# A graph-attention layer with an int8 product on one core: the int8 weights are fetched once and quantized in pairs by GpSimd, VectorE and ScalarE, the weight ring gets a sixth slot, and the end of the kernel is split anew

**Profile.** One profiled execution on the slowest core, in us unless ns is written; L12 is line 12 of the kernel. 1 busy time (PEld: TensorE's weight loads), 2 busy tenths in 40 slices (PEclk: granted clock), 3 DMA queues, 4 the chain that ended last, 5 costly groups with the idle time before them and its releaser, 6 DMA issues.

```text
span 196.1 us, 3313 instructions
## 1 busy us (share of the span) xinstructions
PE 179.1 (91%) x1341; PEld 161.4 (82%) x1342; DVE 137.1 (70%) x250; ACT 96.5 (49%) x170; POOL 12.8 (7%) x28
## 2 busy tenths in 40 slices
PE   7799999999999984889999979999994989999993
PEld 7698988988999862679997669999993667899663
DVE  4779726999700796967456997541858859899874
ACT  3385113693021674001517695763799849892000
POOL 3000000002020101021100011100000000000002
PEclk9999999999999999799999999999999699999999
DMA  5999999999999999999999999999988656400002
GB/s 123 353 410 419 324 381 361 373 334 423 375 355 392 360 419 416 426 388 359 323 347 303 358 380 419 352 370 421 383 286 331 234 216 246 185 0 3 0 0 80
DMA packets 10066, 59.96 MB, mean 306 GB/s; under 512 B 1762, under 2 KB 2146, under 8 KB 3394
## 3 DMA queue, kind: packets, MB, share of 16 engines
q1 hardware_dynamic: 7700, 48.08, 63.8%
q0 software_dynamic: 1600, 9.96, 14.8%
q10 hardware_dynamic: 752, 1.71, 3.2%
HBM read 58.96 MB, written 0.40 MB: 303 GB/s over the span
## 4 chain that ended last, share of the span: by engine, by line
PE 49%; DMA 27%; DVE 11%; ACT 8%; issue 4%; SPq 0%; ACTq 0%; DVEq 0%
PE bank L887 20%; DMA ring<-weights 9%; PE bank L903 7%; PE bank L905 6%; PE bank L904 6%; DMA rhs_stage<-rhs 5%; DMA rhs_scales<-rsc 5%; DMA rhs_stage<-rhs_cols 5%; DVE w_lo L515 4%; DMA rinv<-rhs_scales 3%; PE bank L1105 3%; DVE rhs_stage L616 2%; ACT rhs_q L352 2%; ACT rhs_stage L350 2%; ACT kvz L430 1%
## 5 line engine op out<-in xcount | busy, mean ns | idle before, releaser
L515 DVE TENSOR_TENSOR w_lo<-ring,w_hi 128x1024 fp32r<-128x1024 f32 (+2 forms) x41 | 47.1, 1192 | 16.6 <-ACT w_hi L344 16.3
L344 ACT ACTIVATE w_hi<-ring 128x1024 fp32r<-128x1024 f32 (+2 forms) x41 | 40.1, 1033 | 15.4 <-DMA ring<-weights 11.6
L887 PEld LDWEIGHTS bank<-xnT,ring 128*128 128x128 f32 x384 | 43.4, 192 | 2.3 <-issue 1.3
L887 PE MATMUL bank<-xnT,ring 128*128 128x96 f32 x384 | 44.4, 276 | 0.8 <-DMA ring<-weights 0.8
L903 PE MATMUL bank<-w_hi,y_parts 128*128 128x512 f32 x48 | 20.1, 419 | 6.3 <-DVE w_lo L515 6.2
L903 PE MATMUL bank<-w_hi,v_parts 128*128 128x256 f32 (+1 forms) x48 | 16.6, 347 | 3.6 <-DVE v_parts L757 2.7
L905 PE MATMUL bank<-w_hi,y_parts 128*128 128x512 f32 x48 | 19.5, 406 | 0.0
L904 PE MATMUL bank<-w_lo,y_parts 128*128 128x512 f32 x48 | 19.3, 402 | 0.0
L903 PEld LDWEIGHTS bank<-w_hi,y_parts 128*128 128x128 f32 x48 | 9.3, 194 | 9.8 <-DVE w_lo L515 8.2
L905 PE MATMUL bank<-w_hi,v_parts 128*128 128x256 f32 (+1 forms) x48 | 16.0, 333 | 0.0
L904 PE MATMUL bank<-w_lo,v_parts 128*128 128x256 f32 (+1 forms) x48 | 15.8, 329 | 0.0
(11 more groups left out here) (189 smaller groups left out, 235.5 us busy)
## 6 DMA issues: line engine op xcount, KB each, us to landing
ring<-weights SPq DMA_DIRECT2D x44, 1024.0 KB, 9.2
rhs_stage<-rhs_cols POOLq DMA_DIRECT2D x4, 1024.0 KB, 9.5
rhs_stage<-rhs POOLq DMA_DIRECT2D x4, 1024.0 KB, 9.0
ring<-weights SPq DMA_DIRECT2D x2, 512.0 KB, 6.7
x_rows<-row_vectors POOLq DMA_DIRECT2D x2, 384.0 KB, 11.9
rinv<-rhs_scales ACTq DMA_DIRECT2D x1, 512.0 KB, 6.8
x_rows<-x_in SPq DMA_DIRECT2D x2, 192.0 KB, 2.6
rhs_stage<-row_vectors ACTq DMA_DIRECT2D x1, 384.0 KB, 8.3
```

The source lines that it names most:

```text
L344: A.activation(w_hi[:, u % PART_BUFS, cs], unit(u)[:, cs], ACT.Copy).then_inc(ev("w_high"), 1)
L515: V.tensor_tensor(w_lo[:, u % PART_BUFS, cs], unit(u)[:, cs], w_hi[:, u % PART_BUFS, cs], ALU.subtract).then_inc(ev("w_low"), 1)
L887: ins = T.matmul(tiles(banks[j // TPB])[:, j % TPB, :], slot(w, q)[:, ((j % 2) * KT + k) * P:((j % 2) * KT + k + 1) * P], src[:, k, :], st ...
```

**Timings so far.**

- time, median of 3 (range): 198.56 us (197.87 to 201.85)
- time of the profiled execution: 197.87 us
- its span: 196.1 us
- PE / PEld busy: 91% / 82%
- DVE / ACT / POOL busy: 70% / 49% / 7%
- granted clock, mean: 0.983
- DMA: 59.96 MB, mean 306 GB/s

**Computes.**

```python
xn = layernorm(x)
# graph attention: six 1024x1024 products, masked softmax over 96 nodes, 16 heads
q, k, v = xn @ wq.T + bq, xn @ wk.T + bk, xn @ wv.T + bv
q2, k2, v2 = q @ wiq.T + biq, k @ wik.T + bik, v @ wiv.T + biv
gnn = softmax(q2 @ k2.T / 8 + mask(src, dst, edge_type)) @ v2 @ wo.T + bo     # by head
# mixer: linear attention with elu + 1 features, then a small GELU network
mq, mk, mv = split(layernorm(xn) * g1 + be1 @ qkv_w + qkv_b)
y1 = xn + linear_attention(mq, mk, mv) @ out_w + out_b
x1 = x + gnn + y1 + gelu(layernorm_g2_be2(y1) @ w1 + b1) @ w2 + b2
# int8 product
lhs = layernorm(x1)
lhs_scale = max(absmax(lhs, axis=1), 1e-12) / 127
rhs_scale = max(absmax(rhs, axis=0), 1e-12) / 127          # one for each column of rhs
q_lhs, q_rhs = clip(round(lhs / lhs_scale)), clip(round(rhs / rhs_scale))
out = x1 + (q_lhs @ q_rhs) * lhs_scale * rhs_scale
```

**Patch.**

- `rhs` is laid out with the eight values of a column in one partition next to each other and fetched once, by the queue of the weights: blocks 0 and 1 at the start, 2 and 3 in the middle. `rhs_cols` is gone, and so is the way of the scales through HBM.
- The maximum of a column: VectorE reduces the eight values of a partition (`max_rhs`), GpSimd's `partition_all_reduce` reduces over the partitions, VectorE makes scale and reciprocal (`scale_columns`).
- Scaling and clipping (`scale_rhs`, `clip_rhs`) go from VectorE to GpSimd; ScalarE still rounds, now with a reordering write.
- Blocks 0 and 1 are handled about the `mk` and `mq` stages, 2 and 3 about `mv` to `k2`. `max_rhs(0)` and `max_rhs(1)` stand between the second and third group of duplicate searches.
- The ring has six slots (`v_parts` now shares memory with `y_parts`).
- At the end: the left half of `q_rows` is rounded by ScalarE, the right by VectorE; the warm-up has 20 matmuls in place of 24; the last output quarter is made in two parts of 128 columns, GpSimd adds the first three quarters, and the last is stored from ScalarE's queue.

```diff
-RING = 5
+RING = 6
-TAIL_WARM = 24
+TAIL_WARM = 20
+FFN_PARTS = ((6, 0, 0, QUARTER), (7, 1, 0, QUARTER), (2, 2, 0, QUARTER), (3, 3, 0, P), (0, 3, P, P))
-        v_parts = sb("v_parts", [P, KT, 2, P], F32R)
+        v_parts = y_parts
...
         @block.sync
+            def load_rhs(c):
+                if c >= 2:
+                    sp.wait_ge(ev("rhs_rounded"), c - 1)
+                sp.dma_start(rhs_stage[:, c % 2, :], rhs[c]).then_inc(ev(f"rhs_full{c % 2}"), 16)
...
             for s in range(2, RING):
                 sp.dma_start(ring[:, s, :], weights[s]).then_inc(ev(f"slot_full{s}"), 16)
+                if s == 3:
+                    load_rhs(0)
+            load_rhs(1)
...
                 sp.dma_start(ring[:, c % RING, :], weights[c]).then_inc(ev(f"slot_full{c % RING}"), 16)
+                if c == FIRST["q2"]:
+                    load_rhs(2)
+                if c == FIRST["q2"] + 2:
+                    load_rhs(3)
...
         @block.gpsimd
+            def max_partitions(c):
+                pool.wait_ge(ev("rhs_pmax"), c + 1)
+                t = ramax[:, c % 2, :]
+                pool.partition_all_reduce(t, t, P, bass.bass_isa.ReduceOp.max).then_inc(ev("rhs_amax"), 1)
+            def scale_rhs(c):
+                pool.wait_ge(ev("rhs_inv"), c + 1)
+                st = rhs_stage[:, c % 2, :].rearrange("p (n k) -> p n k", k=KT)
+                pool.tensor_tensor(st, st, rinv[:, c % 2, :].unsqueeze(2).to_broadcast([P, QUARTER, KT]), ALU.mult)\
+                    .then_inc(ev("rhs_scaled"), 1)
+            def clip_rhs(c):
+                pool.wait_ge(ev("rhs_rounded"), c + 1)
+                pool.tensor_scalar(rhs_q[:, c, :], rhs_q[:, c, :], INT8_MAX, -INT8_MAX, ALU.min, ALU.max)\
+                    .then_inc(ev("rhs_clipped"), 1)
...
+            max_partitions(0)
+            max_partitions(1)
             pool.dma_start(base_rows[:, :], row_vectors[2], accum_op=ALU.add).then_inc(ev("base"), 16)
+            scale_rhs(0)
+            scale_rhs(1)
             pool.wait_ge(ev("mk_feat"), 1)
             pool.memset(kv_ext, 0.0).then_inc(ev("kv_zero"), 1)
...
+            clip_rhs(0)
+            clip_rhs(1)
+            max_partitions(2)
+            max_partitions(3)
+            scale_rhs(2)
+            scale_rhs(3)
...
         @block.scalar
             high_weights(8, 10)
+            act.wait_ge(ev("edge_ps"), 1)
+            round_rhs(0)
             act.wait_ge(ev("chunk_done"), chunk_count("mq", 1))
             add_bias((0, 1), 0, mqT, "mqb", "mqT")
-            high_weights(10, 14)
+            high_weights(10, 12)
+            round_rhs(1)
+            high_weights(12, 14)
...
-            act.wait_ge(ev("scales_stored"), 16)
-            act.dma_start(rinv[:, :], rhs_scales[1:2, :].to_broadcast([P, D])).then_inc(ev("rinv_rows"), 16)
-            high_weights(18, 20)
+            high_weights(18, 22)
...
+            act.wait_ge(ev("lq"), 4)
+            A.activation(xl_rows[:, 0:HALF], xl_rows[:, 0:HALF], ACT.Copy, bias=ROUND).then_inc(ev("lq_magic_a"), 1)
+            act.wait_ge(ev("lq_magic_a"), 1)
+            A.activation(q_rows[:, 0:HALF], xl_rows[:, 0:HALF], ACT.Copy, bias=-ROUND).then_inc(ev("q_rows_a"), 1)
...
         @block.vector
-            for r in range(3):
-                duplicates(r)
-
+            duplicates(0)
+            duplicates(1)
+            max_rhs(0)
+            max_rhs(1)
+            duplicates(2)
...
-            low_weights(0, 8)
+            low_weights(0, 6)
+            scale_columns(0)
+            scale_columns(1)
+            low_weights(6, 8)
...
             low_weights(16, 22)
-            scale_rhs(0)
+            scale_columns(2)
+            scale_columns(3)
             low_weights(22, 24)
-            scale_rhs(1)
...
-            scale_rhs(2)
-            clip_rhs(1)
-            scale_rhs(3)
-            clip_rhs(2)
```

More of the change, by code:

```diff
@@ L43 @@
 PIECES = tuple((b, c * QUARTER, QUARTER) for c, b in enumerate((2, 3, 0, 1)))
-FFN_BANKS = (6, 7, 2, 3)
 Y_BANKS = (7, 4)
@@ L83, with build @@
 NCOLS = COL_B1 + 1
-def build(nc, x, weights, rhs, rhs_cols, cols, row_vectors, edge_cols, edge_rows, etw, out):
+def build(nc, x, weights, rhs, cols, row_vectors, edge_cols, edge_rows, etw, out):
     with ExitStack() as ctx:
@@ L153, in build @@
         lscale = sb("lscale", [N, 4])
[L154 to L158, removed]
+        ramax = sb("ramax", [P, 2, QUARTER])
+        rinv = sb("rinv", [P, 2, QUARTER])
+        rscale = sb("rscale", [P, D])
         q8T = sb("q8T", [P, KT, N], BF16)
@@ L171, in build @@
         y1_rows = kf_rows
-        mvb_rows = rscale[:, :]
+        mkb_rows, mvb_rows = (rhs_q[0:N, c, :].bitcast(F32) for c in (2, 3))
         ediag, far, esum, ecodef, absent, mtmp, ecode_bits = (yT[0:N, i, :] for i in range(7))
@@ L184, in build @@
         src_hot = late[:, E // 2:E // 2 + EC * N // 2].bitcast(BF16).rearrange("p (c n) -> p c n", c=EC)
-        dst_val = rhs_stage[:, 0, 0:EC * N // 2].bitcast(BF16).rearrange("p (c n) -> p c n", c=EC)
-        mkb_rows = rhs_stage[0:N, 1, 0:D]
+        dst_val = rhs_q[:, :, :].rearrange("p a b -> p (a b)")[:, 0:EC * N].rearrange("p (c n) -> p c n", c=EC)
         base_rows, ln2_rows, ln2T = x_rows, xn_rows, yT
@@ L251, in _ @@
                 sp.dma_start(ring[:, c % RING, :], weights[c]).then_inc(ev(f"slot_full{c % RING}"), 16)
-            for c in range(4):
+                if c == FIRST["q2"]:
+                    load_rhs(2)
+                if c == FIRST["q2"] + 2:
+                    load_rhs(3)
+            for c in range(3):
                 cs = slice(c * QUARTER, (c + 1) * QUARTER)
[L254 to L257, removed]
+                sp.wait_ge(ev("out_ready_pool"), c + 1)
                 sp.dma_start(out[:, cs], x1_rows[:, cs]).then_inc(ev("out_stored"), 16)
@@ L285, in _ @@
             pool.dma_start(xn_rows[:, :], row_vectors[4], accum_op=ALU.add).then_inc(ev("xn_outb"), 16)
-            pool.wait_ge(ev("kf_rows"), 2)
-            pool.dma_start(rhs_stage[:, 1, :], rhs_cols[1]).then_inc(ev("rhs_full1"), 16)
+            max_partitions(0)
+            max_partitions(1)
             pool.dma_start(base_rows[:, :], row_vectors[2], accum_op=ALU.add).then_inc(ev("base"), 16)
+            scale_rhs(0)
+            scale_rhs(1)
             pool.wait_ge(ev("mk_feat"), 1)
             pool.memset(kv_ext, 0.0).then_inc(ev("kv_zero"), 1)
[L291 to L296, removed]
             pool.wait_ge(ev("base"), 16)
             pool.dma_start(base_rows[:, :], row_vectors[3], accum_op=ALU.add).then_inc(ev("base"), 16)
-            pool.wait_ge(ev("rhs_rounded"), 1)
-            pool.dma_start(rhs_stage[:, 0, :], rhs[2]).then_inc(ev("rhs_full0"), 16)
+            clip_rhs(0)
[4 more added lines that the diff above has]
+            scale_rhs(3)
             pool.wait_ge(ev("y1_rows"), 2)
@@ L305, in _ @@
             pool.dma_start(base_rows[:, :], y1_rows[:, :], accum_op=ALU.add).then_inc(ev("base"), 16)
-            pool.wait_ge(ev("rhs_rounded"), 2)
-            pool.dma_start(rhs_stage[:, 1, :], rhs[3]).then_inc(ev("rhs_full1"), 16)
-            for c in range(2):
+            clip_rhs(2)
+            clip_rhs(3)
+            for c in range(3):
                 cs = slice(c * QUARTER, (c + 1) * QUARTER)
@@ L351, in round_rhs @@
                 act.wait_ge(ev("rhs_magic"), c + 1)
-                A.activation(rhs_q[:, c, :], st, ACT.Copy, bias=-ROUND).then_inc(ev("rhs_rounded"), 1)
+                A.activation(rhs_q[:, c, :].rearrange("p (k n) -> p k n", k=KT), st.rearrange("p (n k) -> p k n", k=KT),
+                             ACT.Copy, bias=-ROUND).then_inc(ev("rhs_rounded"), 1)
             deviation(0)
@@ L368, in _ @@
             act.wait_ge(ev("lnT"), 2)
-            act.wait_ge(ev("padding"), 2)
+            act.wait_ge(ev("padding"), 1)
             A.activation(ln_parts[:, :, 0, 0:N], lnT[:, :, :], ACT.Copy).then_inc(ev("ln_high"), 1)
@@ L372, in _ @@
             add_bias((2, 3), 0, qT, "bq", "qT")
+            act.wait_ge(ev("keyrow"), 1)
             act.dma_start(mkb_rows, row_vectors[0]).then_inc(ev("mk_bias_loaded"), 16)
@@ L407, in _ @@
                 A.activation(y_parts[:, TPB * h:TPB * (h + 1), 0, 0:N], tiles(Y_BANKS[h]), ACT.Copy).then_inc(ev("y_high"), 1)
-            act.wait_ge(ev("scales_stored"), 16)
-            act.dma_start(rinv[:, :], rhs_scales[1:2, :].to_broadcast([P, D])).then_inc(ev("rinv_rows"), 16)
-            high_weights(18, 20)
+            high_weights(18, 22)
             act.wait_ge(ev("chunk_done"), chunk_count("q2", 3))
             add_bias((0, 1), 1, q2T, "biq", "q2T")
[L413 to L416, removed]
+            high_weights(22, 24)
+            round_rhs(2)
             deviation(2)
             A.activation(warm[:, 3:4], eps[:, :], ACT.Exp).then_inc(ev("warm"), 1)
-            round_rhs(1)
             act.wait_ge(ev("chunk_done"), chunk_count("k2", 1))
             add_bias((0, 1), 0, k2T, "bik", "k2T")
```

(78 more changed lines are left out.)

5 lines of the change are left out of this document (removed).

**Outcome.** The edit cost 6.9% of the run time.

The kernel became slower: 213.15 us (median of 12 runs, 210.96 to 214.75) against 200.86 us for the kernel before on the same chips (197.73 to 205.23), a ratio of 1.069, interval 1.063 to 1.075. The forecast was 193.0 us, 189 to 200, from a time before of 198.56 us, so a ratio of about 0.97. The ratios compare only the fast executions of both kernels, as a few of each took longer, while medians and ranges hold all of them. The profiled execution has a span of 210.7 us at a mean clock of 0.951, against 196.1 us and 0.983.

What follows compares the result with a forecast made beforehand. TensorE was taken to bound the kernel, with its idle time and the clock lost after it to be won. Gains of 11 us minus 5.5 us of costs saved 5.5 us: 193.0 us, 8 in 10 between 189.0 and 200.0.

Steps and rivals of the forecast that it cites:

- 4 us, plus 1.5 us of clock, against the change in mk: In mk: two column maxima of 2.28 us ahead of product and first w_lo start mk some 4 us later; idle costs 1.5.
- the gap of mv: TensorE's idle and clock loss in mv, laid to late weights; less DMA and a sixth slot win 6 of 7.5 us.
- the gap of v2: TensorE's loss from the last rhs block on; earlier load and scaling off VectorE win 4 of 5.3 us.
- the tail: End of kernel: ScalarE rounding the first half, the split last quarter and fewer warm-ups give 1 us.
- the partition reduction as the danger: GpSimd's reductions for blocks 0 and 1, unmeasured: up to 7 us each free; 15 us was the strongest slower case.
- The way to the slower side: A 15 us reduction delays VectorE before mk's last two units; TensorE waits some 14 us more, half not won back: 203 us.
- 5.6 us by estimate: GpSimd's product for a block of 2048, estimated from 0.7 us for 256 columns; GpSimd was said to have room.

**Why the prediction was wrong.**

The main cause: the work on rhs blocks 0 and 1 was put into the program order of VectorE and ScalarE just where TensorE waits for what these two make of the weights of mk and mv. With both parts of that work left out, the changed kernel took 0.989 of the time before in place of 1.069. With only VectorE's and GpSimd's part left out it took 1.022, with only ScalarE's part left out 1.022 too. The intervals are 0.01 to 0.02 wide on each side, so the split between the two is rough, while the whole is not.

Point by point:

- **The forecast set 4 us, plus 1.5 us of clock, against the change in mk. This is the term that failed.** The next product, mq, began 15.3 us later (66.97 against 51.67), and VectorE's last subtraction for mk ended about 17 us later. The forecast had the maxima right (4.47 us for two, 3.2 of them felt), but the sum held nothing else: 4.5 us of late start, 4.0 us of scales and reciprocals and 5.5 us beside GpSimd were missing. VectorE's scales and reciprocals were taken for free: a reciprocal of 128x256 takes 1.75 us, both blocks together 4.0 us, and they stand ahead of the last two subtractions (`w_lo`).
- **It did not see that GpSimd's product holds VectorE.** The last two `w_lo` took 7.82 us beside GpSimd's scaling and 2.29 us when GpSimd was made to wait for them: 5.5 us. The Trainium skill, "GPSIMD Engine Reference", section "Specifications", says that GpSimd's SBUF interfaces are shared with VectorE and that instructions with two SBUF inputs or in a two-port mode contend. The trace agrees for the subtractions, which have two SBUF inputs and were held. Two mask operations with one input were held too (3.79 us in place of 0.20); whether they ran in a two-port mode, no run shows. A reciprocal beside the same product kept its 1.75 us.
- **It left the early loads out of the sum.** The first chunk of k stood behind a block of rhs and came 2.9 us late, and TensorE then ran one chunk at a granted clock of 0.68 (5.44 us in place of 3.74). Behind it VectorE began the duplicate searches 4.5 us late. This term is not nothing: with the column work left out, mq still began 6.8 us later than before, and with both parts left out 12.8 us later in an execution whose first chunk of k came 6.1 us late. With the two blocks loaded further back, k began at 23.80 again, but VectorE then waited 4.99 us for the second block, and mq began at 67.6 all the same. The late loads are not the main cause of the loss, as they are still there in the kernel that takes 0.989; what they cost in it is not separated.
- **It counted on 6 us in the gap of mv, and 0.6 came.** The gap was there to be won: with the rounding left out, mq and mv took 26.1 us in place of 31.8 before. (mq also began 15.7 us later there, which gives the weights more time to arrive, so how much of this the saved transfers bring is open.) It was spent again by ScalarE, which now rounds two blocks (12 us) between the `w_hi` of mv: with only VectorE's and GpSimd's part left out, mq and mv still took 32.3 us. The forecast looked for what the change takes off VectorE and the DMA system and never laid ScalarE's new order beside mv. The reordering copy alone takes 3.9 us where the plain one took 1.92.
- **It counted on 4 us in the gap of v2. That came:** the last block's load is issued 38 us earlier (87.5 against 125.9), from k2 to the end the span is 4.1 us shorter, and the stretch of the scores and the start of v2 is 17.48 of 18 us busy at a clock of 1.00. But the stretch before it, from q2 to k2, became 4.0 us longer, by the same two causes as in mk (the scales and reciprocals stand ahead of the last two `w_lo`, which took 7.79 us beside GpSimd's product). With GpSimd made to wait for these `w_lo`, k2 began 5.4 us earlier, and k2 then lost it again waiting behind ScalarE's later rounding. The forecast had no term for it.
- **It counted on 1 us in the tail.** From the last weight product to the end it is 12.5 us before and 12.2 us after (196.1 - 183.6, 210.7 - 198.5): ScalarE's two passes over a half take 0.63 us each, where VectorE's take 0.42, so the left half became ready hardly earlier.
- **It named the partition reduction as the danger, at 15 us each.** It takes 1.08 us. (Half of 14 us on top of 193 us is also 200 us, not the 203 us that it gave for this case.) The way to the slower side was the right stage and the wrong operation. GpSimd's product was put at 5.6 us by estimate, and takes 3.76 alone; the danger lay in what it does to VectorE.

What stays open: what the early loads of blocks 0 and 1 cost by themselves. What GpSimd does in the 11 us between a partition reduction and its next product wasn't tried. A version with GpSimd's scaling and ScalarE's rounding of blocks 0 and 1 both set into a stretch that can bear them, which would leave no work out, wasn't tried either.

**What to carry to other kernels.**

When work is moved onto an engine that is idle on average, lay its new order beside every stage in which another engine waits for it. Here VectorE was 70% and ScalarE 49% busy before the change, but in mk and mv each `w_hi` and `w_lo` was awaited. And work given to GpSimd is not off VectorE while GpSimd runs a long instruction: on a path that TensorE waits for, count VectorE's operations with two SBUF inputs as waiting for the end of that instruction; here two operations with one input waited too. When an experiment that only moves a suspected cost changes nothing, leave the cost out instead: four ways of moving work or loads gave 1.05 to 1.09, leaving the work out gave 0.99.

**What the runs showed of the hardware.**

- GpSimd and VectorE took turns by whole instructions. Beside two products of GpSimd (3.76 us each alone) two VectorE operations of 0.20 us took 3.79 us each. GpSimd pays too, though little: its pair took 8.49 us beside the subtractions, 7.55 us where these were done before. The Trainium skill, "GPSIMD Engine Reference", section 3.1, has 4.5 us for a float32 addition of two operands of 2048 columns; here the product, one of whose operands repeats each value eight times, took 3.76.
- A maximum over 128 partitions of 256 columns took GpSimd 1.08 us by its span. Spans on GpSimd are rough, but where VectorE took the result soonest, it did so without a wait 1.9 us after it had handed over the maxima.
- From such a reduction to the next product GpSimd needed 11 us in the run in which nothing else made it wait (end of reduction at 63.3, product at 75.4, of which 1.2 us are a DMA issue). The Trainium skill, "GPSIMD Engine Reference", section "Terminology", tells of kernel libraries that are loaded into a GpSimd core's instruction memory at run time; no run here shows whether that is what the pause is.
- VectorE's reciprocal of 128x256 took 1.75 us, a scale of the same size 0.23 to 0.28 us.
- ScalarE's copy of 128x2048 from float32 to bf16 took 1.91 us in order and 3.9 us when it read every eighth element of a row.
